# Moving the preparation of the second FFN weight from the gate/up stage into attention

### What is the reference?

```python
# one layer on x (4, 4096, 2048): 16 heads of 128, 4 KV heads
x = layernorm(x + attention(x, wq, bq, wk, bk, wv, bv, wo, bo))
xq  = ste(x, axis=-1)            # int8 rounding with a scale for each row:
w1q = ste(w_gate_up, axis=-1)    #   scale = max(max|v| / 127, 1e-8)
gate, up = split(xq @ w1q.T)     #   v -> clip(round(v / scale)) * scale
h   = silu(gate) * up            # (tokens, I = 5632)
hq  = ste(h, axis=-1)
w2q = ste(w_down, axis=-1)       # w_down is (2048, 5632)
x = layernorm(x + hq @ w2q.T)
```

### Which lines change?

The second weight's blocks are prepared during attention. Seven blocks use the half of `xo` with the second group's tokens, which are first stored to a DRAM tensor and loaded back ahead of that group; the other nine use the first group's half once its queries are made. A block takes 52 attention steps, in which nine pieces of VectorE work are put: four maxima of a quarter of the block, the scale, and four times the scaling with rounding and the subtraction, both on VectorE now, each quarter with its own transpose and store. The next block's load is issued after the last piece. In gate and up these steps are gone.

```diff
+    W2A = 7
+    W2P = 52
+    W2S = (0, 4, 8, 12, 14, 16, 25, 34, 43)
+    def w2_first(b):
+        return (496 + W2P * (b - W2A)) if b >= W2A else 24 + W2P * b
+    w2_at = {w2_first(b) + o: (b, i) for b in range(NC)
+             for i, o in enumerate(W2S)}
...
     # sync (DMA issue), attention
+        e.dma_start(out=m.xpark_d, in_=m.xo[:, 16384:32768]).then_inc(
+            st_xp, 16)
+        load_w2(0)
+        for k in range(NK):
+            n, j = divmod(k, NS)
+            if n and j == 6:
                 inverse_sums(n - 1)
+            if n and j == 23:
                 store_at(n - 1)
+            if k == w2_first(W2A - 1) + W2P:
+                e.wait_ge(v_w2q, 4 * W2A)
+                e.wait_ge(st_w2, 64 * W2A)
+                e.dma_start(out=m.xo[:, 16384:32768],
+                            in_=m.xpark_d).then_inc(ld_xp, 16)
+            if k == w2_first(W2A) - 12:
+                load_w2(W2A)
+            if k - 1 in w2_at and w2_at[k - 1][1] >= 5:
+                b, i = w2_at[k - 1]
+                turn_w2(b, i - 5)
+                if i == 8 and b + 1 not in (W2A, NC):
+                    load_w2(b + 1)
+            if k - 6 in w2_at and w2_at[k - 6][1] >= 5:
+                b, i = w2_at[k - 6]
+                store_w2(b, i - 5)
...
     # vector, attention
+        def w2_max(b, j):
+            e.wait_ge(ld_w2, 16 * (b + 1))
+            ...
+            e.reduce_max(m.qsc[:, j:j + 1],
+                         m.w2raw[w2_room(b)][:, j * W2C:(j + 1) * W2C],
+                         axis=AX.X, apply_absolute_value=True).then_inc(
+                             v_w2s, 1)
+        def w2_int(b, j):
+            ...
+            e.tensor_scalar(m.w2q16[r][q % 2][:],
+                            m.w2raw[r][:, j * W2C:(j + 1) * W2C],
+                            m.qsc[:, 5:6], 1536.0, ALU.mult,
+                            ALU.add).then_inc(v_w2q, 1)
+            e.wait_ge(v_w2q, q + 1)
+            e.tensor_scalar(m.w2qi[r][q % 2][:], m.w2q16[r][q % 2][:],
+                            1536.0, None, ALU.subtract).then_inc(v_w2i, 1)
...
+            if k in w2_at:
+                b, i = w2_at[k]
+                if i < 4:
+                    w2_max(b, i)
+                elif i == 4:
+                    w2_scale(b)
+                else:
+                    w2_int(b, i - 5)
...
     # scalar, gate and up
-        def w2_quant(b):
-            ...
-            e.activation(m.w2q16[:], m.w2raw[:], AF.Identity,
-                         bias=m.c1536[:], scale=m.qsc[:, 11:12]).then_inc(
-                             a_w2q, 1)
...
     # sync, gate and up
-            for b, i in w2_at.get(s, ()):
-                if i == 2:
-                    load_w2(b + 1)
-                if 4 <= i < 8:
-                    turn_w2(b, i - 4)
-                if i == 8:
-                    e.wait_ge(tr_w2, 64 * (b + 1))
-                    e.dma_start(out=m.w2T_d[b], in_=m.w2Ts[:]).then_inc(
-                        st_w2, 16)
```

More of the change, by code:

```diff
@@ L104, in __init__ @@
         self.w2T_d = dram("w2T_d", [NC, 128, I], BF16, "Internal")
+        self.xpark_d = dram("xpark_d", [128, 16384], BF16, "Internal")
         self.rrow_d = dram("rrow_d", [2, 8, 128], F32, "Internal")
@@ L188, in __init__ @@
         self.rr = at("rr", R3 + 75776, 256, F32)
+        WQ = I // 4
+        self.w2raw = [at(f"w2raw{i}", o, I, F32)
+                      for i, o in enumerate((32768, 0))]
+        self.w2q16 = [[at(f"w2q16{i}{j}", o + 4 * I + 2 * WQ * j, WQ, F16)
+                       for j in range(2)] for i, o in enumerate((32768, 0))]
+        self.w2qi = [[at(f"w2qi{i}{j}", o + 4 * I + 2 * WQ * j, WQ, BF16)
+                      for j in range(2)] for i, o in enumerate((32768, 0))]
+        self.w2Ts = [at(f"w2Ts{i}", o + 4 * I + 4 * WQ, WQ, BF16)
+                     for i, o in enumerate((32768, 0))]
         self.wo = at("wo_s", 0, NC * C, BF16)
@@ L218, in __init__ @@
         self.hmax = at("hmax", R3 + 40960, T, F32)
-        self.w2Ts = at("w2Ts", R3 + 49152, I, BF16)
         self.sg = [at(f"sgl{i}", R3 + 60416 + i * 2048, 512, F32)
@@ L225, in __init__ @@
                     for i in range(4)]
-        self.w2raw = at("w2raw", 24576, I, F32)
-        self.w2q16 = at("w2q16", 47104, I, F16)
-        self.w2qi = at("w2qi", 47104, I, BF16)
         self.gt = [at(f"gt{i}", 58368 + i * 2048, 512, F32)
@@ L305, in _program, with w2_room @@
     hmax_seq = list(range(NST - 7)) + list(range(NST - 7, NST))
[L307 to L311, removed]
-    W2C = NI // 4 * 128
+    W2C = NI // 4 * 128
+    W2A = 7
+    W2P = 52
+    W2S = (0, 4, 8, 12, 14, 16, 25, 34, 43)
+    def w2_room(b):
+        return int(b >= W2A)
+    def w2_first(b):
+        return (496 + W2P * (b - W2A)) if b >= W2A else 24 + W2P * b
+    w2_at = {w2_first(b) + o: (b, i) for b in range(NC)
+             for i, o in enumerate(W2S)}
     seq = [(tg, ob, hf) for tg in range(NT // 4) for ob in range(NOB)
@@ L405, in _program @@
     ld_w2 = m.sem("ld_w2")
+    st_xp = m.sem("st_xp")
+    ld_xp = m.sem("ld_xp")
     st_w2 = m.sem("st_w2")
@@ L438, in _program @@
     a_w16 = m.sem("a_w16")
-    a_w2q = m.sem("a_w2q")
     a_silu = m.sem("a_silu")
@@ L478, in _program @@
     v_w2s = m.sem("v_w2s")
+    v_w2q = m.sem("v_w2q")
     v_w2i = m.sem("v_w2i")
@@ L587, in load_at, with load_w2, turn_w2, store_w2 @@
                         in_=src).then_inc(ld_at[tt % 2], 16)
-        for n in range(NH):
-            if n:
+        def load_w2(b):
+            r = w2_room(b)
+            if b == 0:
+                e.wait_ge(st_xp, 16)
+                e.wait_ge(p_k, 8 * KV)
+                e.wait_ge(p_v, 8 * 4)
+            elif b == W2A:
+                e.wait_ge(p_q, 2 * H)
+            else:
+                e.wait_ge(v_w2q, 4 * b)
+            e.dma_start(out=m.w2raw[r][:],
+                        in_=m.w2_d[b * 128:(b + 1) * 128, :]).then_inc(
+                            ld_w2, 16)
+        def turn_w2(b, j):
+            r, q = w2_room(b), 4 * b + j
+            e.wait_ge(v_w2i, q + 1)
+            if q:
+                e.wait_ge(st_w2, 16 * q)
+            e.dma_start_transpose(
+                out=m.w2Ts[r][:].rearrange("p (c o) -> p c o", o=128),
+                in_=m.w2qi[r][q % 2][:]).then_inc(tr_w2, 16)
+        def store_w2(b, j):
+            q = 4 * b + j
+            e.wait_ge(tr_w2, 16 * (q + 1))
+            e.dma_start(out=m.w2T_d[b][:, j * W2C:(j + 1) * W2C],
+                        in_=m.w2Ts[w2_room(b)][:]).then_inc(st_w2, 16)
+        e.wait_ge(v_x, 32)
+        e.dma_start(out=m.xpark_d, in_=m.xo[:, 16384:32768]).then_inc(
[4 more added lines that the diff above has]
+            if n and j == 6:
                 inverse_sums(n - 1)
+            if n and j == 23:
                 store_at(n - 1)
-            if n == NH - 2:
+            if k == w2_first(W2A - 1) + W2P:
[13 more added lines that the diff above has]
+                store_w2(b, i - 5)
+            if k == (NH - 2) * NS + 23:
                 e.wait_ge(p_q, 2 * NH)
+                e.wait_ge(st_w2, 64 * NC)
                 e.wait_ge(cast_wo, 16 * 8)
@@ L646, in turn_x @@
                 in_=m.q16i[tt % 2][:]).then_inc(tr_x[tt % 2], 16)
[L648 to L664, removed]
         load_xt(0)
@@ L741, in sync @@
                 load_w1(6)
-                load_w2(0)
             elif s == 2:
@@ L769, in sync @@
                 e.wait_ge(a_w16, 2 * NI)
-                e.wait_ge(st_w2, 16 * NC)
                 load_slab(0)
@@ L902, in q_proj @@
                     wait_free(th)
+                    if n == H and th == 0:
+                        e.wait_ge(ld_xp, 16)
                     if n == 0:
@@ L1351, in rows_at, with w2_scale @@
                             ALU.mult).then_inc(v_at, 1)
+        def w2_max(b, j):
+            e.wait_ge(ld_w2, 16 * (b + 1))
+            if b and j == 0:
+                e.wait_ge(v_w2s, 7 * b - 2)
+            e.reduce_max(m.qsc[:, j:j + 1],
+                         m.w2raw[w2_room(b)][:, j * W2C:(j + 1) * W2C],
+                         axis=AX.X, apply_absolute_value=True).then_inc(
+                             v_w2s, 1)
+        def w2_scale(b):
+            done = 7 * b
+            e.wait_ge(v_w2s, done + 4)
+            e.reduce_max(m.qsc[:, 4:5], m.qsc[:, 0:4], axis=AX.X).then_inc(
+                v_w2s, 1)
+            e.wait_ge(v_w2s, done + 5)
+            e.tensor_scalar(m.s2a[:, b:b + 1], m.qsc[:, 4:5], 1.0 / 127.0,
+                            1e-8, ALU.mult, ALU.max).then_inc(v_w2s, 1)
+            e.wait_ge(v_w2s, done + 6)
+            if b:
+                e.wait_ge(v_w2q, 4 * b)
+            e.reciprocal(m.qsc[:, 5:6], m.s2a[:, b:b + 1]).then_inc(v_w2s, 1)
+        def w2_int(b, j):
+            r, q = w2_room(b), 4 * b + j
+            e.wait_ge(v_w2s, 7 * b + 7)
+            if q >= 2:
+                e.wait_ge(tr_w2, 16 * (q - 1))
+            e.tensor_scalar(m.w2q16[r][q % 2][:],
```

(16 more changed lines are left out.)

### What did one profiled run look like?

One profiled execution on the slowest core, in us unless ns is written; L12 is line 12 of the kernel. 1 busy time (PEld: TensorE's weight loads), 2 busy tenths in 40 slices (PEclk: granted clock), 3 DMA queues, 4 the chain that ended last, 5 costly groups with the idle time before them and its releaser, 6 DMA issues.

```text
span 3549.6 us, 50525 instructions; the slowest of 8 cores (3529.2 to 3549.6 us)
## 1 busy us (share of the span) xinstructions
PE 3466.9 (98%) x16096; PEld 1556.4 (44%) x16096; DVE 2283.4 (64%) x2913; ACT 1750.2 (49%) x1644; POOL 152.8 (4%) x141
## 2 busy tenths in 40 slices
PE   7999999999999999999999999999999999999998
PEld 3444444444444444444444444444444444444444
DVE  3337888888888888787666565666566553626352
ACT  2108999999999999333344343344344321101010
POOL 1220000000000000233000000000000000000000
PEclk9999999999999999999999999999999999999999
DMA  9411232211111113688989879989889667879683
GB/s 308 138 48 33 60 75 60 51 37 37 33 37 40 37 40 98 176 214 214 277 208 255 223 213 245 254 213 265 219 227 235 160 199 266 272 233 296 228 289 119
DMA packets 514975, 588.65 MB, mean 166 GB/s; under 512 B 353696, under 2 KB 452384, under 8 KB 485792
## 3 DMA queue, kind: packets, MB, share of 16 engines
q1 hardware_dynamic: 509728, 560.25, 55.7%
q0 software_dynamic: 4992, 25.17, 4.2%
HBM read 430.02 MB, written 111.28 MB: 152 GB/s over the span
## 4 chain that ended last, share of the span: by engine, by line
PE 79%; DMA 7%; DVE 6%; SPq 4%; issue 2%; ACT 2%; DVEq 0%; POOL 0%; ACTq 0%; POOLq 0%
PE pS L1125 16%; PE pV L1005 12%; PE pS L986 12%; PE pV L1125 8%; PE pS L1159 8%; PE pM L905 6%; PE pS L1071 5%; PE pV L1159 5%; SPq L635 3%; DMA wT<-wqi 2%; PE pS L881 2%; DMA hraw<-h_d 2%; PE pS L866 2%; DVE hraw L1591 1%; DVE pvraw L1336 1%
## 5 line engine op out<-in xcount | busy, mean ns | idle before, releaser
L1770 ACT ACTIVATE pring<-pS,betaM 128x1024 bf16<-128x1024 f32 x1024 | 1097.7, 1116 | 90.1 <-PE pS L986 81.2
L1125 PE MATMUL pS<-xqT,wT 128*128 128x512 bf16 x3744 | 820.3, 380 | 14.6 <-DMA wT<-wqi 14.6
L986 PE MATMUL pS<-qh,k_fm 128*128 128x512 bf16 x2048 | 610.1, 380 | 3.8 <-ACT pring L1770 2.2
L1005 PE MATMUL pV<-pring,v_tm 128*128 128x512 bf16 x2048 | 603.1, 379 | 7.7 <-DVE pvraw L1336 7.6
L1125 PEld LDWEIGHTS pS<-xqT,wT 128*128 128x128 bf16 x3744 | 366.2, 98 | 458.8 <-issue 20.1
L1125 PE MATMUL pV<-xqT,wT 128*128 128x512 bf16 x1888 | 421.3, 381 | 8.6 <-DMA wT<-wqi 5.8
L1159 PE MATMUL pS<-slab,hq 128*128 128x512 bf16 x1848 | 407.9, 382 | 10.1 <-DMA slab<-w2T_d 6.1
L905 PE MATMUL pM<-xo,wq 128*128 128x512 bf16 x1024 | 383.5, 381 | 3.2 <-DMA wq<-wqb 3.2
L1392 DVE TENSOR_TENSOR tree<-pring 128x2048 bf16<-128x2048 bf16 x256 | 312.4, 1221 | 34.7 <-ACT pring L1770 23.4
L1005 PEld LDWEIGHTS pV<-pring,v_tm 128*128 128x128 bf16 x2048 | 198.1, 98 | 252.9 <-issue 22.4
L986 PEld LDWEIGHTS pS<-qh,k_fm 128*128 128x128 bf16 x2048 | 194.9, 97 | 259.6 <-issue 121.9
(11 more groups left out here) (118 smaller groups left out, 2661.3 us busy)
## 6 DMA issues: line engine op xcount, KB each, us to landing
wraw<-w SPq DMA_DIRECT2D x88, 1024.0 KB, 6.5
slab<-w2T_d SPq DMA_DIRECT2D x128, 704.0 KB, 11.2
w2raw<-w SPq DMA_DIRECT2D x16, 2816.0 KB, 12.2
h_d<-hst SPq DMA_DIRECT2D x176, 256.0 KB, 5.4
hraw<-h_d SPq DMA_DIRECT2D x32, 1408.0 KB, 10.3
stg<-xb SPq DMA_DIRECT2D x32, 1024.0 KB, 12.5
w2T_d<-w2Ts SPq DMA_DIRECT2D x16, 1408.0 KB, 8.1
wq<-wqb POOLq DMA_DIRECT2D x32, 512.0 KB, 6.3
```

Source lines behind the costliest of these rows:

```text
L986: i = e.matmul(m.pS[k % 2][:, th * 512:(th + 1) * 512], key, m.qh[n % 2][:, th * 512:(th + 1) * 512], start=True, stop=True)
L1005: i = e.matmul(m.pV[:, th * 512:(th + 1) * 512], val, m.pring[:, sl + th * 512:sl + (th + 1) * 512], start=(j == 0), stop=(j == NS - 1))
L1125: i = e.matmul(pGU[s % 3][:, gu * 512:(gu + 1) * 512], m.wT[p % 2][gu][:, c * 128:(c + 1) * 128], m.xqT[:, c * T + k * 512: c * T + (k + 1 ...
L1770: e.activation(m.pring[:, (k % 12) * TG:(k % 12 + 1) * TG], m.pS[k % 2][:], AF.Exp, bias=m.betaM[n % 2][:, kb:kb + 1], scale=1.0).then_inc ...
```

### How fast was the old version?

| | |
|---|---|
| time, median of 3 runs | 3554.32 us |
| time of the profiled execution | 3551.22 us |
| its span on the slowest core, core 5 | 3549.6 us |
| spans of the 8 cores | 3529.2 to 3549.6 us |
| PE (TensorE) busy | 3466.9 us, 98% |
| DVE (VectorE) busy | 2283.4 us, 64% |
| ACT (ScalarE) busy | 1750.2 us, 49% |
| mean granted TensorE clock | 0.993 to 0.995 |

### What happened to the run time?

The kernel now needs 5.1% more time.

The kernel became slower: 1.0511 times the time before, 95% interval 1.0477 to 1.0545, which is about 181 us on 3553 us.

A forecast was written before the change was run, and what follows sets the result against it. The prediction took TensorE to bound both stages, with little room on VectorE in attention. It summed 3554 + 58 (attention) - 20 (gate and up) = 3592 us and predicted 3590 us, 8 times in 10 between 3545 and 3635 us.

The forecast's parts named there:

- 58 us more in attention: Attention: VectorE falls behind and stops TensorE, 3.6 us for each of 16 blocks, 58 us in all.
- 20 us less in gate and up: Gate and up: work leaving it frees only TensorE's idle time, about 5 us in 300, some 20 us over the stage.
- this term: Attention: the next load takes 12.2 us but is wanted after 9 us, so VectorE may stand another 1 to 3 us.
- the subtraction: Attention: 12 us of added VectorE work a block less 9.7 us idle in its 52 steps, 2.3 us more than is free.
- Parking the tokens: Storing and reloading the second group's tokens: claimed to be hidden, with nothing added to the sum.
- The rival that the prediction named: Whole kernel: attention keeps its pace, the load lands in time, gate and up gives back 20 us: 3534 us; no separate chance.

### Why was the prediction wrong?

The forecast was 3590 us, between 3545 and 3635 us: 3554 us, 58 us more in attention (3.6 us for each of 16 blocks, of which 2.3 us for work that does not fit into VectorE's free time and 1.3 us for a load that comes late), 20 us less in gate and up. The kernel took 3729 to 3742 us. The direction was right, the size was not: attention became 214 us longer, not 58. Both terms of the 3.6 us failed.

**The main cause: the load of the next block came late, and VectorE stood for it in front of work that did not need it.** One buffer serves a block until its last scaling, so the next load, 2.8 MB, left only then, some eight steps ahead of the first maximum. VectorE waited for it 14 times, 98.5 us in all, 22.2 us at most. With the same bytes and the same VectorE work, but the block loaded in four quarters as its places came free, these waits were gone and the kernel took 1.0218 in place of 1.0511 times the time before: 104 of the 181 us.

The prediction had this term (a load of 12.2 us has 9 us until the first maximum wants it, so VectorE "may stand for another 1 to 3 us") and mis-sized it: the wait was 98.5/14 = 7.0 us in the mean, and the late load cost 104/16 = 6.5 us a block. Read for the 14 late blocks in turn, VectorE's other work between the last piece and the wait lasted 9.1 us in the mean, as forecast (7.5 us at the longest wait). The 12.2 us were right as a median. What was left out stands on the load's side. Its issue is behind a DMA transpose that needs the last piece's result: 1.5 to 2.8 us from the end of the piece to the issue of the load in 12 blocks, 7.5 and 8.2 us in two where a transpose held the queue for 8 to 9 us, 2.6 us in the mean. And the landing is a range, 10.1 to 27.9 us with a mean of 13.3 us over these 14. 2.6 + 13.3 - 9.1 = 6.8 us, against the 7.0 us measured. The longest landing fell together with a weight cast's transfer (22.0 us to landing) and the transpose (22.7 us). That these held it up is only argued; it was not tried.

**Part of that cost: TensorE's clock.** In the longest wait TensorE stood behind VectorE, and its granted clock was at 0.50, 1.2 of 2.4 GHz, when it began again after 23 us. For the same 16096 matmuls its busy time was 3505.9 us with the late load and 3475.2 us with the quarters, so about 31 us of the difference between the two went into running at the lower level (the mean granted clock was 0.979 and 0.994 on the two slowest cores). The prediction put this at nothing: it took the clock of before, 1.00 in attention, for granted. The Trainium skill's page "TensorE: Matmul & The Clock Gate", section "HAM oscillation — how this bites in real kernels", describes this pattern: waits for DMA between bursts of matmuls after which each burst starts cold. The trace agrees, with the wait for DMA reaching TensorE through VectorE here: 0.50 in the windows of the longest wait, and with the load in quarters 1.00 in a 300 us window of attention (1000 to 1300 us) where it was 0.95 with the late load.

**The second cause: the work itself.** The prediction set 12 us a block against 9.7 us of VectorE's idle time in the block's 52 steps and charged the difference, 2.3 us. The work was sized well (12.8 us). The step that failed is the subtraction: with the load out of the way, the 204.6 us of work made attention 102 us longer, 6.4 us a block, while VectorE was idle for 137 of the 1276 us of attention.

For the maxima, the free time was counted over the wrong stretch. All four maxima and the scale stand in the first 16 of the 52 steps. With the load in quarters these stretches, from a block's first maximum to its first scaling, took 356 us over the 16 blocks, and VectorE was busy in 340 of them; with the maxima over 64 of 1408 columns they took 295 us. That is 61 of the 64 us that the maxima cost. The same subtraction over 16 steps comes out near it, as an estimate from these rows: 6.9 us of work (four times 1.61 and 0.46) less 3.0 us free (9.7 * 16/52) is 3.9 us a block, against 61/16 = 3.8. A kernel with the maxima spread over the block was not run.

For the scaling and the subtraction, enough free time did not suffice. With small maxima 114.9 us of work, 7.2 us a block, less than the 9.7 us that were free, still made attention 40 us longer; with all pieces on 64 columns, 48 us of work, it was 9 us. A likely reason, argued and not tried by itself: masks, copies of the values and query steps are wanted by TensorE two or three steps after they can start; a piece of 1.5 us (scaling and subtraction) in front of them comes out of that lead at once, and the idle time that follows does not give it back, as TensorE cannot catch up: it was busy 298 of 300 us.

Half of the work put into attention is the maxima, 103.2 of 204.6 us: 1613 ns for 1408 columns against 941 ns for the scaling of the same columns. The Trainium skill's page "VectorE: DVE Perf Modes", section "The perf-mode tier table (the rule you actually need)", lists the reduction as an operation with only the slowest of VectorE's modes and the scaling of float32 with twice that rate; the two rows agree in direction, 1.7 to 1.

**What was right.** Gate and up gave back 23 us where 20 were forecast, and nothing more was to be had: TensorE was busy 300 of 300 us in a window from its middle. Parking the tokens and the new transfers cost little: with all VectorE pieces on 64 columns, and every transfer in place, the kernel took about 3531 us, 17 us under the kernel before. The rival that the prediction named, attention that keeps its pace with 3534 us, is about where this kernel lies, without nearly all of the work; with all of it the fastest kernel that was run took about 3630 us.

The parts, from the runs: about 104 us for the late load (its clock included), 64 us for the maxima, 30 us for the rest of VectorE's work (1.0038 against 0.995 times the time before), less the 17 us by which the kernel without nearly all that work is faster: the 181 us measured. Each part is the difference of two kernels that follow each other, so they must add up to the whole. That the order matters little shows in one pair: with small maxima the late load cost 105 us (one execution), with full ones 104.

### What carries over to other kernels?

When work is moved to an engine that serves another one in order, ask at each inserted piece how long the consumer's next operand can wait, count the free time over the steps in which the pieces stand and not over a longer stretch, and treat it as an upper bound of what is free, not as a budget. A load that can be issued only when the last user of its single buffer is done needs a lead of its landing time plus what stands before it in the queue; freeing and loading the buffer in parts gives that lead without more room. An instruction that may wait for a transfer belongs behind the small operations that others wait for, not ahead of them; this order follows from the longest wait, in which TensorE needed four small operations that stood behind the blocked one, and was not run.

### What did the runs show of the hardware?

- A wait of VectorE costs about its full length where TensorE follows it: 98.5 us of waits cost about 104 us, give or take 13 us, although TensorE went on for about 3 us in the longest of the 14; about 31 us of the cost are matmuls at the lower clock.
- The same 2816 KB load landed in 10.1 to 27.9 us in attention, where the DMA queues are much emptier (share 0.35 to 0.43) than in gate and up before (0.85 to 0.99), and the median was the same in both, 12.2 us: emptier queues did not make it faster, and its slowest landing was later than before (27.9 against 14.3 us).
